# Unread products of a block of ones in the layer-0 attention loop of TensorE

**Profiler page.** One profiled execution on the slowest core, in us unless ns is written; L12 is line 12 of the kernel. 1 busy time (PEld: TensorE's weight loads), 2 busy tenths in 40 slices (PEclk: granted clock), 3 DMA queues, 4 the chain that ended last, 5 costly groups with the idle time before them and its releaser, 6 DMA issues.

```text
span 695.9 us, 11227 instructions
## 1 busy us (share of the span) xinstructions
PE 554.2 (80%) x3496; PEld 441.1 (63%) x3496; DVE 409.8 (59%) x1221; ACT 187.7 (27%) x407; POOL 285.3 (41%) x355
## 2 busy tenths in 40 slices
PE   5867889889867856656640868999999999999995
PEld 3535666566555745545540455979797979797984
DVE  4345877777764422122255635696868686858584
ACT  1223432333210311111110222333333333334230
POOL 6353335533313767777774512232232323221221
PEclk9977877887756976787875576999999999999998
DMA  6278001100113777576444310000000000000000
GB/s 192 75 257 290 22 31 34 34 23 11 34 33 111 208 177 177 129 184 157 68 52 83 122 60 1 1 16 1 16 1 16 0 15 0 16 1 16 1 16 16
DMA packets 34577, 47.00 MB, mean 68 GB/s; under 512 B 6830, under 2 KB 28342, under 8 KB 34534
## 3 DMA queue, kind: packets, MB, share of 16 engines
q1 hardware_dynamic: 24998, 35.50, 15.9%
q0 software_dynamic: 7680, 10.33, 8.6%
q10 hardware_dynamic: 1856, 0.63, 0.4%
HBM read 32.51 MB, written 13.92 MB: 67 GB/s over the span
## 4 chain that ended last, share of the span: by engine, by line
PE 37%; DMA 12%; issue 10%; POOL 6%; DVE 4%; ACT 1%; POOLq 1%; DVEq 0%; SPq 0%; ACTq 0%
PE bank L94 6%; PE bank L96 5%; PE bank L95 5%; PE bank L1189 5%; DMA sum_scratch<-x_all,give 4%; DMA sum_scratch<-y_b,give 4%; DMA sum_scratch<-y_a,give 4%; PE bank L1211 3%; PE bank L1229 2%; POOL act_low L598 2%; PE bank L1173 2%; PE bank L1191 1%; POOL sum_scratch L546 1%; PE bank L1123 1%; PE bank L1204 1%
## 5 line engine op out<-in xcount | busy, mean ns | idle before, releaser
L598 POOL TENSOR_TENSOR act_low<-act,act_high 128x256 fp32r<-128x256 f32 x64 | 46.9, 733 | 114.1 <-DVE act_high L1802 114.1
L94 PE MATMUL bank<-hT,gu_all_cut 128*128 128x256 f32 x256 | 75.5, 295 | 0.0
L95 PE MATMUL bank<-hT_low,gu_all_cut 128*128 128x256 f32 x256 | 72.5, 283 | 0.0
L830 ACT ACTIVATE silu<-bank 128x256 f32<-128x256 f32 x64 | 23.8, 383 | 117.1 <-PE bank L96 117.0
L96 PE MATMUL bank<-hT,late_cut 128*128 128x256 f32 x192 | 55.0, 286 | 0.0
L94 PEld LDWEIGHTS bank<-hT,gu_all_cut 128*128 128x128 f32 x256 | 49.4, 193 | 2.2 <-issue 2.0
L1814 DVE SCALAR_TENSOR_TENSOR delta<-bank,share_c,delta 128x256 f32<-128x256 f32 x112 | 48.8, 477 | 1.8 <-PE bank L96 1.1
L95 PEld LDWEIGHTS bank<-hT_low,gu_all_cut 128*128 128x128 f32 x256 | 49.2, 192 | 0.2
L1798 DVE TENSOR_TENSOR act<-silu,bank 128x256 f32<-128x256 f32 x64 | 26.9, 420 | 36.1 <-ACT silu L830 35.4
L94 PE MATMUL bank<-down_all_cut,act_high 128*128 128x256 f32 x128 | 40.0, 312 | 6.1 <-POOL act_low L598 5.2
L1123 PE MATMUL bank<-xbT,late 128*96 128x96 f32 x256 | 34.6, 317 | 7.6 <-DVE xbT L1643 6.9
(11 more groups left out here) (242 smaller groups left out, 1452.4 us busy)
## 6 DMA issues: line engine op xcount, KB each, us to landing
late<-in_gu SPq DMA_DIRECT2D x8, 768.0 KB, 5.7
late<-in_down SPq DMA_DIRECT2D x8, 384.0 KB, 5.4
x_all<-in_gu SPq DMA_DIRECT2D x4, 768.0 KB, 5.2
sum_scratch<-zrow SPq DMA_DIRECT2D x18, 128.0 KB, 2.2
x_all<-in_x SPq DMA_DIRECT2D x8, 256.0 KB, 2.8
gu_all<-in_gu SPq DMA_DIRECT2D x8, 256.0 KB, 7.7
sum_scratch<-x_all SPq DMA_DIRECT2D x8, 256.0 KB, 2.1
rows_scratch<-h_rows SPq DMA_DIRECT2D x8, 256.0 KB, 2.2
```

What stands on the lines that cost most here:

```text
L94: pe.matmul(out, left[0].bitcast(F32R), right[0].bitcast(F32R), start=start, stop=False)
L95: pe.matmul(out, left[0].bitcast(F32R), right[1].bitcast(F32R), start=False, stop=False)
L598: pool.tensor_tensor(act1_low[e % 2][:].bitcast(F32R), act1[e % 2][:], act1_high[e % 2][:], ALU.subtract)\
L830: act.activation(silu1[e % 2][:], banks[5 + e % 2][:, 0:SEQ], ACT.Silu).then_inc(S["silu1_set"], 1)
```

**Timings so far.**

| what | value |
|---|---|
| time, median of 3 | 696.23 us |
| the profiled execution's own time | 697.71 us |
| its span | 695.9 us |
| TensorE busy | 554.2 us (80%) |
| VectorE busy | 409.8 us (59%) |
| mean granted clock of TensorE | 0.844 |
| five bodies in the middle of the loop | 74 to 185 us |

**Computes.**

```python
x = x + cross_attention_0(layernorm(x), ctx, mask)      # 16 heads of 16, 64 keys; softmax, P @ V, Wo, LayerNorm
h = layernorm(x)
logits = h @ gate_weight.T                              # 128 experts, 48 of them kept
top_v, top_i = top_k(softmax(where(kept, logits, -inf)), 8)
pos = number of earlier tokens that chose the same expert   # the slot; valid below 96
xb[expert, pos] = h[token]; y = (silu(g) * u) @ down    # 48 experts x 96 slots
x = x + scatter_add(y * weight)
x = x + attention_1(layernorm(x), ctx); x = x + experts_1(layernorm(x))
```

**Modification.** A new helper multiplies a 128 x 128 block of ones (bfloat16) by the same block, repeated along the free axis to 384 columns. Its output is columns 128 to 511 of bank 4, which nothing reads. One such product stands in front of every second slot product (8 in a body), one in front of the last score products, and eight in front of probabilities-times-V. The latter nine are there from b = 2 on.

```diff
+def keep_busy(pe, out, ones, count, start=True):
+
+    n = out.shape[1] // P
+    for _ in range(count):
+        pe.matmul(out, ones[:], ones[:, None, :].broadcast_to([P, n, P]), start=start, stop=True, skip_group_check=True)
...
+            spare = banks[4][:, P:4 * P]
+
             def d_slots(b, j):
...
                 for k in range(TOPK):
+                    if k % 2:
+                        keep_busy(pe, spare, ones_b, 1, start=False)
                     first = isinstance(b, int) and (b, j, k) == (0, 0, 0)
                     mm = pe.matmul(banks[4][0:CAP, 0:2 * NEW], hot_low[:, j, :, k], hot_value[:, j, :, :, k],
                                    start=first, stop=True, skip_group_check=True)
...
                 if 3 in stages:
                     c_wT(b - 3)
+                if 1 in stages and b > 1:
+                    keep_busy(pe, spare, ones_b, 1, start=b == 2)
                 if 1 in stages:
                     b_s(b - 1, 3)
...
                 if 3 in stages:
                     c_pos(b - 3)
+                if 1 in stages and b > 1:
+                    keep_busy(pe, spare, ones_b, 8, start=b == 2)
                 if 1 in stages:
                     b_pv(b - 1)
```

**After the run.** The edit cost 0.71% of the run time.

The kernel with the change takes 703.14 us, the median of 20 runs (695.2 to 710.65), against 696.63 us of 20 runs before (692.15 to 703.88). The ratio is 1.0071 with an interval from 1.0042 to 1.0100: by this ratio about 4.9 us slower, where 688 us, 8 us faster, was forecast. Ratios leave out disturbed executions, and the profiled execution of the experiment tail_only was a disturbed one (707.1 us of span against a median time of 698.01), so its trace is not compared.

The account below looks back on a forecast made before the run. TensorE, in program order, was taken to bound the layer-0 loop. A gain of 10 us over six full bodies, less about 2 us after the loop, gave 8 us less: 688 us, range 676 to 704.

Parts of the forecast that it names:

- The gain that was forecast for the full bodies: Layer-0 loop: 1.7 us net in each of six full bodies, 10 us in all.
- the products would raise the clock in the full bodies: Low-clock stretch, about 151 to 161 us: some 8 us of busy time would shrink by about 3.5 us at full clock.
- TensorE sets the pace of the loop: Layer-0 loop: TensorE in program order sets the pace, busy 19.32 of 22.34 us in one body, VectorE 16.66.
- the room that VectorE leaves: Layer-0 bodies: VectorE's 16.66 us and its waits for GpSimdE leave room for about 2.4 us at most.
- the eight products ahead of probabilities-times-V would mostly fill the existing wait: Before probabilities-times-V in each body: the eight cost 1.4 us, mostly filling the wait already there, 1.50 us.
- The price of one new product: Each new product of 384 columns: about 0.18 us by estimate at full clock, 0.36 at half.
- The emptying loop: After the loop, 203 to 216 us at clock 0.50: new products lie on the chain, costing about 2 us.
- The strongest way to the other side: Loop: clock falls anyway, each body pays about 2.5 us, some 713 us; chance of slower by over 1%: 0.19.

Follow-up runs that it names:

- tail_only: Against the kernel before: new products only among the slot products of the last four bodies, plus one single product elsewhere; ratio 1.0019 (0.9980 to 1.0058).

**Why the prediction was wrong.**

The gain that was forecast for the full bodies did not come, and the new products cost time where nothing hides them. The main cost that the runs show is that of the new products among the slot products of the emptying loop, the part that is left when no sequence enters its scores any more. From the last reciprocal of the softmax denominators to the end of the slot table this part takes 36.48 us with the change and 32.56 us before, 3.9 us more. In its last two bodies VectorE and TensorE take turns in one chain, and the new products hold that chain up. In the body ahead of these two they cost nothing: TensorE waited there for VectorE's weights (`wsel`) for 1.40 us before and 0.77 us after, and VectorE's next step on the counts starts 11.1 us after the reciprocal in both. Before:

```profile
191.49 0.44 PE L999 MATMUL bank<-cst,wsel 128*128 128x128 f32 x2 [1.40 <-DVE wsel L1452]
...
203.37 1.65 PE L1019 MATMUL bank<-xb_a,y_b 128*96 128x96 bf16 x8
...
206.63 0.22 PE L1008 MATMUL bank<-map_b,countT 128*128 128x48 bf16 x1
```

After:

```profile
198.29 0.44 PE L1006 MATMUL bank<-cst,wsel 128*128 128x128 f32 x2 [0.77 <-DVE wsel L1467]
...
210.17 0.40 PE L1030 MATMUL bank<-xb_a,y_b 128*96 128x96 bf16 x1
...
215.51 0.20 PE L1015 MATMUL bank<-map_b,countT 128*128 128x48 bf16 x1
```

With three products in place of each one, and none in the bodies with a query projection, the stretch took 42.53 us and the kernel 1.56% more (0.90 to 2.22), 10.9 us for a delay of 10.0: the delay reaches the end. With the change less these products the stretch was 32.56 us again and the time 0.25% over before's, with zero inside the interval (-0.11 to 0.60); the change itself has 0.71% (0.42 to 1.00). At their own size, alone, they cost 0.19% (-0.20 to 0.58). So the delay is sure, and its share of the 4.9 us measured is not shown. The eight products ahead of probabilities-times-V are a second cost, taken up below.

Point by point:

- **That the products would raise the clock in the full bodies: right.** It went from 0.78 to 0.87 between 74 and 185 us. With thin products of 8 columns in their place it was 0.80.
- **That TensorE sets the pace of the loop, and a full clock would so bring 1.7 us net in each of six full bodies, 10 us: the step that failed first.** The change without its products in the emptying loop had a clock of 0.89 there and took 0.25% more than before, no gain. In the kernel before, three of the six bodies already take 21.67 to 21.69 us, at clocks of 0.76 to 0.84; the one body of the kernel after that has full clock throughout takes 21.63 us. The forecast was read from a longer body, of 22.34 us. (The slot products, and the new ones among them, stand in four of the six only.) The best body of the changed kernel shows where the return went. Counted from its first query product, the slot products and what stands among them end 0.6 us later in the first half; probabilities-times-V starts at 16.38 us, as before (16.37). At full clock it then ends 1.7 us earlier, and a new wait of 1.4 us follows, for VectorE's normalized rows: VectorE begins them 19.5 us after the first query product in both kernels. The body is 21.63 us long instead of 22.34, 0.7 us shorter. I had taken the room that VectorE leaves, 2.4 us, from its idle time; what ended last was its work up to those rows, and that kept its old pace. Before, a window of TensorE over one of the three bodies (us, busy, clock, DMA share, GB/s) and VectorE's rows in the longer one:

```profile
96.60:118.28 21.68, 19.69 (x115) 0.76 0.09 27
...
159.47 0.73 DVE L1361 TENSOR_SCALAR hs<-x_all,mv_a,rstd_a 128x256 f32 x2
```

  After, both from the best body:

```profile
146.15:167.78 21.63, 19.05 (x132) 1.00 0.08 27
...
165.66 0.72 DVE L1376 TENSOR_SCALAR hs<-x_all,mv_a,rstd_a 128x256 f32 x2
```

- **That the eight products ahead of probabilities-times-V would mostly fill the existing wait: held at full clock only.** The timeline of the kernel after has both cases:

```profile
138.94 2.76 PE L103 MATMUL bank<-ones_b 128*128 128x384 bf16 x8
141.63 1.08 PE L938 MATMUL bank<-prob,early 128*32 128x256 f32 x8
...
160.99 1.47 PE L103 MATMUL bank<-ones_b 128*128 128x384 bf16 x8
162.53 0.64 PE L938 MATMUL bank<-prob,early 128*32 128x256 f32 x8
...
166.44 0.66 PE L906 MATMUL bank<-cst,hs 128*128 128x128 f32 x4 [1.39 <-DVE hs L1376]
```

  At half clock they take 2.76 us, against a wait of at most 1.51 us in all but the first body that has them, and in five of these seven bodies they took 2.69 us or more. The first body above is 24.24 us long, against 21.67 us for the same body before; not all of that is theirs, since TensorE comes to them 17.0 us after the first query product, where before it came to the wait after 14.9 us. Without the products among the slot products, they and the single one ahead of the last scores cost 0.62% (0.24 to 1.01), and with four in place of the eight 0.09% (-0.29 to 0.46). In the change itself, with the higher clock, four in place of eight gave 0.50% over before instead of 0.71%, a difference within the intervals.
- **The price of one new product, 0.18 us at full clock and 0.36 at half: right within a tenth or so.** Eight in a row repeat every 0.16 us at full clock ((1.47 - 0.35) / 7) and every 0.32 us at half ((2.76 - 0.50) / 7). The Trainium skill, page "TensorE: Matmul & The Clock Gate", section "Back-to-back issue gap", gives N / 2.4 + 2.5 ns and N / 1.2 ns as the isolated gap between products of N columns, by estimate 163 and 320 ns for 384. The trace agrees, with 0.16 and 0.32 us.
- **The emptying loop, forecast as 2 us on the chain: mis-sized.** It measured 3.9 us. The last body lost 2.3 us (2.96 to 5.30 us), about what was foreseen for the whole. The slot products of the body before it, which stand between two steps of the same chain, took 2.1 us more (3.26 to 5.34 us); 1.6 us of that reached the start of the last sixteen, as the products behind them ran at a higher clock.
- **The strongest way to the other side, a clock that falls all the same, 713 us: in part.** The clock did still fall in some bodies, and those paid: in the pair of traces three of them in a row are 0.8, 1.3 and 2.6 us longer than the same bodies before, where 2.5 us each was reckoned. The one at full clock is 0.7 us shorter, and the kernel came out at 703.14 us, inside the range of 676 to 704 but on the slower side.

One thing stays open. In the two traces the changed kernel is 10.7 us behind at the end of the slot table, 12.7 us when layer 1 begins, and 4.9 us at the end of the span. Layer 1, from its first attention product to the end, takes 304.6 us there against 312.4 us before, with a higher clock over its first 60 us. TensorE's windows, before and after:

```profile
383.50:443.50 60.00, 50.64 (x217) 0.72 0.16 53
...
396.18:456.18 60.00, 50.51 (x271) 0.81 0.18 53
```

This is hardly the spread of one pair alone: the two kernels with new products only ahead of the scores and of probabilities-times-V took 310.8 and 311.6 us for layer 1, and the five others whose traces are compared, all with new products among slot products, 305.4 to 308.5 us. So part of a delay may be given back there, and 3.9 us can't be set against 4.9 us as a share. Why the clock of layer 1 differs is not known; with the products tripled the end was 10.9 us later all the same.

**What to carry to other kernels.**

Products that only keep the matrix engine's clock up have to be costed at half clock, the state in which they will run when they don't succeed, and placed in a wait that is at least that long. Leave them out of the fill and drain of a pipeline, where the work around them is a serial chain: what stands on that chain adds its time to it. And before counting on a faster engine, look for the wait that ends last behind it, not for the idle time of the other engines, and compare several bodies: some may already run at a low clock as fast as the best one at full clock.

**What the runs showed of the hardware.**

Three products of 8 columns among the slot products hold TensorE no less at full clock than one of 384 columns. With each new product cut into three of 8 columns, these three and two slot products repeat every 0.55 us, at full clock (from 148.11 us in that trace) as at half (from 154.53 us); one of 384 columns and two slot products take 0.51 us at full clock and 0.65 us at half. In a row without the slot products, 24 of 8 columns take 0.82 us at half clock, 0.03 us each. What sets the 0.55 us was not tested; that the change of the stationary operand has a price of its own would fit.
